# The first products of two dense steps inside the last attention block, and a flag made by ScalarE

## What was changed

- The first products of the first two dense steps (`EARLY = 2`) are issued in the eighth attention block, behind its 27th and its 29th product with `Y`; ScalarE does their Gelus and fp16 copies in that block, and VectorE their low halves right behind its part of the block.
- The sums of the eighth block (`post_a`) come behind the first products of the third dense step instead of the first. Its later work moves with it: transposes behind the seventh step instead of the sixth, gate products behind the ninth instead of the seventh.
- The flag of rows without neighbours, `empty`, was an `is_equal` on VectorE from the copy `oT`. It is now `Relu(1 - 3e38 * o)` on ScalarE, read from the bank.
- The first tile's input is turned behind the eighth dense step's first products, not ahead of them, in bank 3 instead of 5.
- For room, the dense steps' hidden values `hd` and the tiles' `h`, `hh`, `hl` change places between two buffers.

```diff
-        TX = 5
+        TX = 3
+        EARLY = 2
...
+            pool.tensor_scalar(steep_e[:], ident[:, D - 1:D], -3e38, None, ALU.mult)
...
                 act.wait_ge(c_used, s * NK + NK)
                 act.activation(oT[:], bank[:, par, :], ACT.Copy).then_inc(oT_copied, 1)
+                need(act, n_ready, s)
+                act.activation(empty[:], bank[:, par, :], ACT.Relu, bias=ident[:, D - 1:D], scale=steep_e[:]).then_inc(empty_ready, 1)
...
+                    if p == 6 and s == NS - 1:
+                        act.wait_ge(turned, NS * NP)
+                        act.wait_ge(c_ready, s * NK)
+                        for j in range(EARLY):
+                            gelu_dense(j)
+                            high_dense(j)
...
             for i, (kind, m) in enumerate(ITEMS):
-                if i + 1 < len(ITEMS) and ITEMS[i + 1] == ("tile", 0):
+                if i < EARLY:
+                    continue
+                if (kind, m) == ("tile", 0):
                     act.wait_ge(expert_ready, 1)
-                if i + 1 < len(ITEMS) and ITEMS[i + 1][0] == "tile":
-                    copy_x(ITEMS[i + 1][1])
+                    copy_x(0)
...
-                if i > 0 and ITEMS[i - 1][0] == "dense":
+                if i > EARLY and ITEMS[i - 1][0] == "dense":
                     high_dense(ITEMS[i - 1][1])
-                if i == 2:
+                if i == 3:
                     post_std(NS - 1)
-                if i == 3:
+                if i == 4:
                     post_c(NS - 1)
-                if i == 6:
+                if i == 7:
                     post_d(NS - 1)
...
-            def post_0(s):
-
-                dve.wait_ge(oT_copied, s + 1)
-                dve.tensor_scalar(empty[:], oT[:], 0.0, None, ALU.is_equal).then_inc(empty_ready, 1)
...
-                    if not first and k == 5:
-                        post_0(s - 1)
...
-            post_0(NS - 1)
+            for j in range(EARLY):
+                low_dense(j)
             for i, (kind, m) in enumerate(ITEMS):
-                if i == 1:
+                if i == EARLY:
                     post_a(NS - 1)
                     post_sum(NS - 1)
                     post_b(NS - 1, 0)
...
+                    if last and k == 26:
+                        pe.wait_ge(wsplit, 2)
+                        pe.wait_ge(slot_ready, 1)
+                        pe.wait_ge(xtc_ready, HEAD + 1)
+                        ffn1_dense(0, 0)
+                    if last and k == 28:
+                        ffn1_dense(1, 1)
...
                 if t == 0:
-                    pe.wait_ge(xtc_ready, NS)
+                    pe.wait_ge(dgelu_done, FC * (E - 1))
...
                 if kind == "tile":
+                    if m + 1 < NT:
+                        next_tile(m + 1)
                     ffn1(i, m)
-                else:
+                elif i >= EARLY:
                     ffn1_dense(i, m)
-                if i == 0:
+                if i == EARLY:
                     post_a(NS - 1)
                 if i >= LAG:
                     second(i - LAG)
-                if i == 5:
+                if i == E - 1:
+                    next_tile(0)
+                if i == 6:
                     post_b(NS - 1)
-                if i == 6:
+                if i == 8:
                     post_c(NS - 1)
```

More of the change, by code:

```diff
@@ L142, in gnn_moe_kernel @@
         empty = sb("empty", [P, ST], F16)
+        steep_e = sb("steep_e", [P, 1])
         all_h = sb("all_h", [P, D + 1], F16)
@@ L182, in gnn_moe_kernel @@
         xtT = carve(2 * TW).bitcast(F16).rearrange("p (r v t) -> p r v t", r=2, v=2)
-        h = carve(2 * FC * TW).rearrange("p (r f t) -> p r f t", r=2, f=FC)
-        hh = carve(HR * FC * TW // 2).bitcast(F16).rearrange("p (r f t) -> p r f t", r=HR, f=FC)
-        hl = carve(HR * FC * TW // 2).bitcast(F16).rearrange("p (r f t) -> p r f t", r=HR, f=FC)
+        hd = carve(GR * FC * ST).rearrange("p (r f t) -> p r f t", r=GR, f=FC)
+        hw = HR * FC * TW // 2
+        h = g_row[:, 0:2 * FC * TW].rearrange("p (r f t) -> p r f t", r=2, f=FC)
+        hh, hl = (g_row[:, 2 * FC * TW + v * hw:2 * FC * TW + (v + 1) * hw].bitcast(F16).rearrange(
+            "p (r f t) -> p r f t", r=HR, f=FC) for v in range(2))
         y_sb = Y[:].rearrange("p k d -> p (k d)")[:, 0:YR * TP * D].rearrange("p (r s d) -> p r s d", r=YR, s=TP)
         at32 = maskT[:].rearrange("p a b c d e -> p (a b c d e)").bitcast(F32)
[L188 to L191, removed]
+        hdw = HRD * FC * ST // 2
+        hdh, hdl = (at32[:, v * hdw:(v + 1) * hdw].bitcast(F16).rearrange("p (r f t) -> p r f t", r=HRD, f=FC) for v in range(2))
+        yin = at32[:, 2 * hdw:2 * hdw + HEAD * 2 * ST].rearrange("p (s v t d) -> p s v t d", s=HEAD, v=2, t=TS)
         gr = share1[:, :]
@@ L625, in route_exp, with gelu_dense, high_dense @@
                 act.activation(pr[:, n0:n1], lg[:, n0:n1], ACT.Exp).then_inc(pr_ready, 1)
+            def gelu_dense(j):
+                e = STEPS_D[j][1]
+                for f in range(FC):
+                    act.wait_ge(dh_ready, FC * j + f + 1)
+                    need(act, dlow_done, j + 1 - GR)
+                    act.activation(hd[:, j % GR, f], bank[:, HD[ITEMS.index(("dense", j)) % 2][f], :], ACT.Gelu,
+                                   bias=b1T[:, FC * e + f:FC * e + f + 1], scale=1.0 / (X_SCALE * W_SCALE)).then_inc(dgelu_done, 1)
+            def high_dense(j):
+                act.wait_ge(dgelu_done, FC * (j + 1))
+                need(act, d2_done, j + 1 - HRD)
+                act.activation(hdh[:, j % HRD], hd[:, j % GR], ACT.Copy, scale=C_SCALE).then_inc(dhigh_done, 1)
             def supertile(s, first=False, last=False):
@@ L677, in gelu @@
                 ins.then_inc(gelu_done, 1)
[L679 to L690, removed]
             for i, (kind, m) in enumerate(ITEMS):
-                if i + 1 < len(ITEMS) and ITEMS[i + 1] == ("tile", 0):
+                if i < EARLY:
+                    continue
+                if (kind, m) == ("tile", 0):
                     act.wait_ge(expert_ready, 1)
-                if i + 1 < len(ITEMS) and ITEMS[i + 1][0] == "tile":
-                    copy_x(ITEMS[i + 1][1])
+                    copy_x(0)
                 if kind == "tile":
                     experts.append(act.value_load(expert[0:1, m:m + 1], min_val=0, max_val=E - 1))
+                    if m + 1 < NT:
+                        copy_x(m + 1)
                     gelu(m)
@@ L806, in _ @@
             POST = 3
-            def post_0(s):
-                dve.wait_ge(oT_copied, s + 1)
-                dve.tensor_scalar(empty[:], oT[:], 0.0, None, ALU.is_equal).then_inc(empty_ready, 1)
             def post_a(s):
                 dve.wait_ge(n_ready, s + 1)
-                dve.reciprocal(rinv[:].rearrange("p (b t) -> p b t", b=2), sums[:, :, :, D]).then_inc(rinv_ready, 1)
+                if s < NS - 1:
+                    ins = dve.reciprocal(rinv[:].rearrange("p (b t) -> p b t", b=2), sums[:, :, :, D])
+                else:
+                    for b in range(2):
+                        ins = dve.reciprocal(rinv[:, 2 * b:2 * b + 2], sums[:, b, :, D])
+                ins.then_inc(rinv_ready, 1)
             def post_sum(s):
@@ L1101, in _ @@
                     post_b(NS - 1, 3)
-                if i == 4:
+                if i == 5:
                     post_c(NS - 1)
-                if i == 8:
+                if i == 9:
                     post_d(NS - 1)
@@ L1206, in rank, with gelu_of, added, ffn1_dense @@
                 ins.then_inc(rank_ready, 1)
+            def gelu_of(item):
+                if item[0] == "tile":
+                    pe.wait_ge(gelu_done, item[1] + 1)
+                else:
+                    pe.wait_ge(dgelu_done, FC * (item[1] + 1))
+            def added(item):
+                if item[0] == "tile":
+                    pe.wait_ge(y_done, item[1] + 1)
+                else:
+                    pe.wait_ge(dadded, item[1] + 1)
+            def ffn1_dense(i, j):
+                s, e = STEPS_D[j]
+                if i >= 2:
+                    gelu_of(ITEMS[i - 2])
+                for f in range(FC):
+                    wh, wl = w1h[:, e, P * f:P * f + P], w1l[:, e, P * f:P * f + P]
+                    dst, x = bank[:, HD[i % 2][f], :], xT_of(s)
+                    mm(dst, wh, x[:, 0], start=True, stop=False)
+                    mm(dst, wh, x[:, 1], start=False, stop=False)
+                    mm(dst, wl, x[:, 0], start=False, stop=True).then_inc(dh_ready, 1)
             def supertile(s, first=False, last=False):
@@ L1255, in _ @@
                                     (w1h[:], w1l[:], w2hl[:].rearrange("p c v d -> p c (v d)"), b2hl[:].unsqueeze(1)))
-            def gelu_of(item):
-                if item[0] == "tile":
-                    pe.wait_ge(gelu_done, item[1] + 1)
-                else:
[L1262 to L1269, removed]
             def ffn1(i, t):
@@ L1300, in ffn2 @@
```

(13 more changed lines are left out.)

## What the kernel has to compute

```python
# N = 4096, D = 128, hidden 256, E = 8; all fp32
h = inlayer2 @ W.T + b
logits = (h @ w1 + b1)[:, None] + (h @ w2 + b2)[None, :]
coefs = softmax(leaky_relu(logits, 0.01) - 1e9 * (1 - (adj > 0)))
x = x + coefs @ layernorm(x)
xf = layernorm(x)
probs = softmax(xf @ gate_w + gate_b)
top2_vals, top2_idx = top_k(probs, 2)
cw = zeros((N, E)); cw[rows, top2_idx] += top2_vals
for e in range(E):
    acc += cw[:, e] * (gelu(xf @ W1[e] + b1[e]) @ W2[e] + b2[e])
x = x + acc
```

## Where the time went without the edit

| | |
|---|---|
| median of 3 runs (lowest, highest) | 475.42 us (475.42, 478.28) |
| the profiled execution's own time | 474.09 us |
| its span in the trace | 472.1 us |
| mean granted clock of TensorE | 0.973 |
| TensorE (PE) busy | 423.9 us, 90% |
| VectorE (DVE) busy | 370.8 us, 79% |
| ScalarE (ACT) busy | 187.3 us, 40% |
| GpSimd (POOL) busy | 172.6 us, 37% |

### Profiler output for the unedited kernel

The page is one execution under the profiler, slowest core; times in us unless marked ns, Lnnn a source line. Parts: engine busy times, 40 slices in busy tenths (PEclk is TensorE's granted clock), DMA queues, the critical chain, the costliest instruction groups (busy, mean ns, idle before and its releaser), DMA issues.

```text
span 472.1 us, 6948 instructions
## 1 busy us (share of the span) xinstructions
PE 423.9 (90%) x2306; PEld 226.2 (48%) x2306; DVE 370.8 (79%) x844; ACT 187.3 (40%) x319; POOL 172.6 (37%) x211
## 2 busy tenths in 40 slices
PE   2699999989978999999999799998589899999995
PEld 2582444434423534445344345445357566656553
DVE  0437788799899899898999898965548677757786
ACT  1619930032310121020211121319666766667762
POOL 8920502002002202002000077777102777777491
PEclk9859999999999999999999989999999999999999
DMA  5999999999951999968900011111500333211552
GB/s 187 203 106 105 105 106 152 200 164 132 103 52 8 110 144 220 122 64 73 105 2 1 0 40 47 35 52 47 150 1 13 115 94 98 87 46 46 158 154 82
DMA packets 45428, 43.97 MB, mean 93 GB/s; under 512 B 4449, under 2 KB 41585, under 8 KB 45138
## 3 DMA queue, kind: packets, MB, share of 16 engines
q0 software_dynamic: 20928, 25.13, 44.2%
q1 hardware_dynamic: 23714, 18.39, 14.4%
q10 hardware_dynamic: 752, 0.02, 0.1%
HBM read 81.86 MB, written 11.99 MB: 199 GB/s over the span
## 4 chain that ended last, share of the span: by engine, by line
PE 52%; DVE 27%; ACT 9%; DMA 6%; issue 4%; ACTq 0%; SPq 0%; DVEq 0%
PE bank L1214 24%; DVE c L982 13%; DVE maskT L748 4%; DMA x<-in_x 4%; PE bank L1133 3%; ACT maskT L690 2%; DVE maskT L1058 2%; PE bank L1251 2%; PE bank L1327 2%; PE bank L1297 2%; ACT x L559 2%; DMA share<-in_L_gnn_inlayer 2%; PE bank L1309 2%; PE bank L1311 1%; PE bank L1310 1%
## 5 line engine op out<-in xcount | busy, mean ns | idle before, releaser
L1214 PE MATMUL bank<-c,Y 128*128 128x512 f32 x512 | 236.9, 607 | 14.0 <-DVE c L982 13.4
L982 DVE SCALAR_TENSOR_TENSOR c<-g_row,r_col,maskT 128x512 f32<-128x512 f32 x256 | 179.6, 740 | 13.4 <-PE bank L1214 11.2
L1214 PEld LDWEIGHTS bank<-c,Y 128*128 128x128 f32 x512 | 91.9, 191 | 143.0 <-DVE c L982 79.9
L511 POOL DMA_INDIRECT choice_y<-Y,mask x54 | 60.5, 1120 | 45.7 <-DVE Y L1052 30.7
L496 POOL DMA_INDIRECT sorted_x<-rows,share x40 | 45.3, 1133 | 67.3 <-DVE share L951 55.4
L444 POOL DMA_DIRECT2D mask<-in_adj x24 | 15.5, 655 | 146.0 <-DVE maskT L748 146.0
L1058 DVE SCALAR_TENSOR_TENSOR maskT<-g_row,maskT 128x1024 f16<-128x1024 f32 x24 | 32.1, 1337 | 28.9 <-ACT maskT L690 28.9
L748 DVE STREAM_TRANSPOSE maskT<-mask 128x1024 uint32<-128x1024 uint32 x32 | 39.4, 1233 | 0.0
L684 ACT ACTIVATE g_row<-bank,b1T 128x512 f32<-128x512 f32 x48 | 31.7, 686 | 18.4 <-PE bank L1311 18.2
L1327 PE MATMUL bank<-w2hl,maskT 128*128 128x128 f16 x192 | 34.0, 222 | 0.0
L1329 PE MATMUL bank<-w2hl,maskT 128*128 128x128 f16 x192 | 33.8, 221 | 0.0
(11 more groups left out here) (193 smaller groups left out, 645.4 us busy)
## 6 DMA issues: line engine op xcount, KB each, us to landing
mask<-in_adj POOLq DMA_DIRECT2D x24, 512.0 KB, 18.8
mask<-in_adj POOLq DMA_DIRECT2D x32, 128.0 KB, 25.7
mask<-sorted_x SPq DMA_DIRECT2D x27, 132.0 KB, 2.7
sorted_x<-share SPq DMA_DIRECT2D x2, 1584.0 KB, 29.1
maskT<-choice_y SPq DMA_DIRECT2D x10, 256.0 KB, 4.8
share<-in_L_gnn_inlayer SPq DMA_DIRECT2D x2, 1024.0 KB, 9.6
share<-in_x POOLq DMA_DIRECT2D x8, 256.0 KB, 11.8
out<-x SPq DMA_DIRECT2D x8, 256.0 KB
```

What stands on the lines that cost most here:

```text
L511: pool.indirect_dma_start(out=choice_y, out_offset=bass.IndirectOffsetOnAxis(ap=xt_id[:, t % XR, i, D:D + 1].bitcast(U32), axis=0), in_=y_ ...
L982: dve.scalar_tensor_tensor(c[:, k % CR].rearrange("p (s i) -> p s i", i=32), g_row[:, s * ST:s * ST + ST].rearrange("p (s i) -> p s i", i= ...
L1214: mm(bank[:, par, :], Y[:, k], c[:, k % CR], start=(k == 0), stop=(k == NK - 1)).then_inc(c_used, 1)
```

## A guess before measuring

Where the change acts, TensorE was taken to set the pace first, inside the eighth attention block, and ScalarE afterwards. Gains of 2.8 + 1.3 + 0.5 = 4.6 us gave 470.8 us, range 466.5 to 475.0.

## Timing with the edit

Change in run time: -0.48%.

| | before | after |
|---|---|---|
| median of 19 runs each | 475.89 us | 473.82 us (472.87 to 475.50) |
| ratio to the kernel before | | 0.9952, 95% interval 0.9941 to 0.9963 |
| the profiled execution's own time | 474.09 us | 473.31 us |
| its span | 472.1 us | 471.2 us |
| PE, DVE, ACT busy | 423.9, 370.8, 187.3 us | 426.0, 369.0, 192.9 us |

The change makes the kernel faster by 2.1 us in the medians, 0.48% by the ratio. The interval excludes both no change and a gain of 1%. So the traces tell where time goes, and the medians and ratios how much it is.

The account below looks back on a forecast made before the run.

Parts of the forecast that it names:

- first term: Behind the eighth attention block: third step's Gelu starts 1.77 us earlier, second step's 1.06 us copy already made; about 2.8 us.
- second term: Behind the eighth block: the last block's later transposes and gate products let TensorE fill some of 5.69 us idle; 1.3 us.
- third term: In the attention blocks: VectorE loses an operation of 0.45 us in each; counted as 0.5 us in all.
- rival: Last block's layernorm starts later, its wait falls between tiles, ScalarE's 0.6 us flag delays sums; 2.6 us unrecovered: about 479 us.

## Looking back

### Why the prediction was wrong by half

The forecast was 470.8 us, 4.6 us faster, as the sum of three terms: 2.8 us from ScalarE's work moved into the eighth attention block, 1.3 us from the later place of the last block's remaining work, and 0.5 us from the flag taken off VectorE. Measured were 473.82 us against 475.89, a ratio of 0.9952 (0.9941 to 0.9963): the range of 466.5 to 475.0 us held it and so did the direction, but the gain is under half of the forecast.

**The main cause of what was gained.** ScalarE's Gelus and copies of two dense steps, and a table load, 5.92 us together, run in the eighth block while ScalarE would be idle. With this work alone put back behind the block, and the block's sums kept in time, the kernel took 478.04 us, ratio 1.0057 instead of 0.9952: the work is worth 5.0 us (3.9 to 6.1 by the intervals). Against it stand the two steps' products on TensorE, which has no gap in the block: they lengthen it by 2.59 us in the traces. The difference, 2.4 us, is about the measured gain (0.48%, 2.3 us). That the run without ScalarE's part was 2.6 us slower than the kernel before is no second proof, as it follows from the two other ratios; no run moved the products alone.

**The first term held.** The forecast said that the third step's Gelu would come 1.77 us sooner, with the second step's copy of 1.06 us already made, and so the path 2.8 us. The trace has 1.88 us at the third step's Gelu, with the copy made: 2.94 us. But the lead did not simply run on, as the forecast had it. ScalarE next waits 2.80 us for the fourth step's products, and at the sixth step's Gelu, with the same work done but for the flag, it is 0.18 us behind. The last block's layernorm starts 2.26 us later than before, counted from the seventh block's copy. Behind it one dense step less is to do, and the first tile's Gelu follows it in 15.45 us instead of 19.43. The difference, 3.98 - 2.26 = 1.72 us, is the lead at the first tile. So the size of this term came out right, in part by luck: the way on which it was to reach the end was another.

**The second term was the error.** "The transposes and gate products of the last block move one or two steps back, which should let TensorE fill some of the 5.69 us: I take 1.3 us." Nothing in the rows led from a later place to a gain. TensorE's idle time did shrink, from 5.69 to 3.97 us at the same distance behind the block (14.9 to 33.9 us), but the path ran elsewhere. TensorE's longest waits there (3.96 us before, 2.37 us after) end with VectorE's low halves, which wait for ScalarE; and with ScalarE's wait of 2.67 us ahead of the last block's layernorm taken away, the kernels before and after were 4.3 and 3.5 us faster. That layernorm begins 15.31 us behind its block, 15.64 us before the change, so only 0.33 us came there, though ScalarE has one step (2.3 us) and a table load (1.28 us) less to do between the two: in their place stand the flag of 0.77 us and the wait of 2.80 us for the fourth step's products. Letting those products go first cut that wait to 1.04 us but brought the first tile forward by only 0.57 us in the trace.

The other part of the later work, the first tile's turn, took time in the traces. At the eighth step's Gelu the kernel after is 3.29 us ahead, at the first tile's 1.72 us, because the first tile is now turned behind the eighth step and not ahead of it: from the one Gelu to the other it takes 5.08 us against 3.51 us. With the turn put back ahead, the first tile came 1.31 us sooner behind the block in the trace; the time of 472.30 us, ratio 0.9941 (0.9920 to 0.9962), doesn't part it from the kernel after. So no gain was seen for this term, and by the traces a loss; no run put the transposes and gate products alone back in their old place.

**The third term wasn't seen.** VectorE's 0.42 us for the flag stood where VectorE was bound to wait for TensorE in any case: ten coefficient tiles and the flag took 7.83 us, the ten tiles alone 7.82 us, and one block lasts 31.57 us either way. With the flag moved alone, the kernel took 475.98 us, ratio 1.0015 (1.0000 to 1.0030). That TensorE limits the loop was known when the term was booked at 0.5 us; a share of a removed operation may be booked only where a wait for it is seen.

**The rival.** It said that the last block's layernorm starts later, that its wait falls between the tiles, and that ScalarE's flag holds up the sums, so that nothing comes back for the 2.6 us. Behind its block the layernorm starts no later, and the flag held nothing up: the sums' reciprocal comes 2.81 us behind the block, 2.80 us before. The wait is there, but in both kernels and between dense steps: ScalarE waits 2.67 us for two operations of 0.17 and 0.16 us that stand in VectorE's queue behind a low half and an addition. Taking it away brought the kernel after to 469.47 us (0.9878), but the kernel before to 471.60 us (0.9910) as well. It is a price of both kernels, and by the intervals at most 0.7 us of the missing gain is due to it.

**What stays open.** The last 0.5 us of the lead (1.72 us at the first tile, 1.24 us at the last) goes between the fifth and the sixth tile, where the routing of the last rows stands; it wasn't tried. The lead at the end of the two traces is smaller than the gain in the medians, as the profiled execution of the kernel before was 1.8 us faster than its median; where its other executions lose that time isn't known. With the flag given back to VectorE in the kernel after, the time was 474.44 us, ratio 0.9971 (0.9954 to 0.9988), so beside the two early steps a part of up to 0.4% for the flag isn't excluded.

### What to carry to other kernels

Work that is moved into a stage in which its engine is idle pays by about its length, less what its inputs cost on the engine that is full there: here 5.0 us (of 5.92 us) for 2.6 us. Book a gain for reordered work only if a wait in the rows names the reordered piece as what ended it; idle time on an engine that waits for a chain through other engines doesn't measure what can be gained by filling it. A lead that is read at one point of a trace has to be read where both kernels have done the same work. And a wait that stands in the trace of both kernels explains no difference between them: it has to be taken out of both before it is called a cause.

### What the runs showed of the hardware

The low clock costs in this kernel, and a change of order moves it. In the chain of the kernel after, where the fifth step's second and the eighth step's first products stand (start, duration, what), the first products take twice the 0.22 us that they took in the block:

```profile
342.16 0.37 PE bank L1342
...
345.39 0.43 PE bank L1243
345.82 0.43 PE bank L1244
346.25 0.43 PE bank L1245
346.67 0.26 PE bank L1243
```

The granted clock there was 0.50, the level of 1.2 GHz, after TensorE had waited 2.37 us for VectorE, up to 342.16 us; from 335 to 352 us its mean was 0.80. The kernel before has the same piece in its chain, one step earlier, after a wait of 3.96 us:

```profile
342.66 0.43 PE bank L1309
343.09 0.42 PE bank L1310
343.52 0.43 PE bank L1311
```

From the durations in the two chains, against those of the same operations at the full clock, I estimate that the low clock costs the path 1.6 us in either kernel. So it isn't what halved the gain, though the mean of that stretch was 0.90 before: the rest of the low clock in the kernel after lies from 336 to 340 us, where the chain goes through ScalarE and VectorE.

With the layernorm's operations ahead in VectorE's queue the same stretch had 1.00, though TensorE had waited 2.02 us up to 335.65 us and waited 1.18 us again in it (columns as in the windows above):

```profile
335.00:352.00 17.00, 13.49 (x162) 9.69 (x163) 11.01 (x26) 13.10 (x22) 0.00 (x0) 1.00 0.35 96
```

In these traces the first tile came 4.35 us sooner by this order: 2.78 us are the layernorm's start (15.31 to 12.53 us behind the block), and the other 1.57 us are about what the low clock had cost. In the kernel before the same edit left the clock of that stretch at 0.90 and brought the first tile 2.86 us forward, of which 2.79 us are the layernorm's start. The times, 3.5 and 4.3 us, don't show this part: their intervals overlap.

ScalarE's Relu cost no table load: from 20 us to the sixth tile the traces have 12 loads each, without and with the eight Relus. The Trainium skill's page "ScalarE: Activation LUTs", section "Table sets: the hidden batching unit", says that cheap functions such as relu and copy are in every set, and the trace agrees. The Trainium skill's page "ScalarE: Activation LUTs", section "What ACT_TABLE_LOAD costs", gives about 1283 ns for a load and about 1380 ns for a drain with it, 2.66 us for a switch. The load is 1.28 us in the trace, too, but no drain is seen: the load at 314.57 us ends at 315.85, and the Gelu starts at 315.87. Here a switch costs 1.3 us, and that measurement decides.
